# Experts in groups of 128 rows, and an output stage with x loaded ahead and biases added in place

## The edit

Groups have 128 rows, not 256, so that there are 39 groups of one slice each, and weights are gathered for each of them. In the output stage x has six buffers and not four and is loaded as ScalarE is through with a buffer; `yt` has four buffers and not two, VectorE adds the biases to `yt` itself, and this is stored; GpSimd's addition is gone. Four loads of W1 and three of W2 are issued between the stores, a fourth of W2 behind them. The x that was in `accscr` is loaded again in the MLP stage, into the buffer of the gathered rows (`gr`), and added by VectorE. Left out below are wider tables for the sorting, names of semaphores, and the two instructions that fill `gcm`.

```diff
@@ -44,7 +44,7 @@
 
 
 
-GR = 256
+GR = 128
 NGR = (2 * T - NTRU) // GR + NTRU
 NSL = NGR * GR // 128
 NROW = NGR * GR
...
@@ -302,8 +302,8 @@
 
     WoR = at("wo_r", (128, 8 * D), BF16, 64 * KB)
     xnb = [at(f"xnb{i}", (128, D), F32, (160 + 4 * i) * KB) for i in range(2)]
-    xo = [at(f"xo{i}", (128, D), F32, (168 + 4 * i) * KB) for i in range(4)]
-    yt = [at(f"yt{i}", (128, D), F32, (184 + 4 * i) * KB) for i in range(2)]
+    xo = [at(f"xo{i}", (128, D), F32, (168, 172, 176, 180, 56, 60)[i] * KB) for i in range(6)]
+    yt = [at(f"yt{i}", (128, D), F32, (184, 188, 152, 156)[i] * KB) for i in range(4)]
     y16 = [at(f"y16_{i}", (128, D), BF16, (192 + 2 * i) * KB) for i in range(2)]
     junk = at("junk", (128, D), BF16, 200 * KB)
     YN16 = at("yn16", (128, 8 * T), BF16, 0)
...
@@ -421,37 +422,39 @@
                             ).then_inc(st_yg[s % 2], 16)
 
         def xo_load(t):
-            e.dma_start(xo[t % 4][:, :], x_d[t * 128:(t + 1) * 128, :]
-                        ).then_inc(ld_xo[t % 4], 16)
+            e.dma_start(xo[t % 6][:, :], x_d[t * 128:(t + 1) * 128, :]
+                        ).then_inc(ld_xo[t % 6], 16)
 
         for i in range(NPC):
             yg_store(i)
-            if i == P_O[NSL - 3, 1]:
+            if i == P_O[NSL - 2, 1]:
 
                 for t in range(4):
                     xo_load(t)
 
+        e.wait_ge(pe_pv, NST)
+        xo_load(4)
+        xo_load(5)
+
+        def w2_load(i):
+            e.dma_start(W2R[i][:, :], w2_d[i, :, :]).then_inc(ld_w2[i], 16)
+
+
         e.wait_ge(cv_1, 256)
         e.wait_ge(cv_2, 256)
-        e.wait_ge(pe_qk, NST)
         e.wait_ge(pool_y, 40)
-        for i in range(4):
-            k = W1_LATE[i]
-            e.dma_start(W1R[k][:, :], w1_d[i, :, :]).then_inc(ld_w1b, 16)
-
-        def w2_load(i):
-            e.dma_start(W2R[i][:, :], w2_d[i, :, :]).then_inc(ld_w2[i], 16)
-
-
         for t in range(NTT):
-            e.wait_ge(pool_r, t + 1)
-            e.dma_start(acc_d[t * 128:(t + 1) * 128, :], xo[t % 4][:, :]
+            if t < 4:
+                e.dma_start(W1R[W1_LATE[t]][:, :], w1_d[t, :, :]).then_inc(ld_w1b, 16)
+            if t + 6 < NTT:
+                e.wait_ge(act_xn, t + 1)
+                xo_load(t + 6)
+            elif t < 13:
+                w2_load(t - 10)
+            e.wait_ge(dve_xb, t + 1)
+            e.dma_start(acc_d[t * 128:(t + 1) * 128, :], yt[t % 4][:, :]
                         ).then_inc(st_r[t % 4], 16)
-            if 2 <= t and t + 2 < NTT:
-                e.wait_ge(st_r[(t + 2) % 4], 16 * ((t + 2) // 4))
-                xo_load(t + 2)
-        for i in range(4):
-            w2_load(i)
+        w2_load(3)
 
         e.wait_ge(dve_yn, NTT)
         e.wait_ge(pe_yt, NTT)
@@ -467,6 +470,9 @@
                     e.wait_ge(st_out[u % 2], 16 * (u // 2))
                 e.dma_start(ro[u % 2][:, :], acc_d[u * 128:(u + 1) * 128, :]
                             ).then_inc(ld_ro[u % 2], 16)
+                if u >= 1:
+                    e.wait_ge(dve_cb, 3 * u)
+                e.dma_start(gr[:, :], x_d[u * 128:(u + 1) * 128, :]).then_inc(ld_gx, 16)
         e.wait_ge(st_out[0], 16 * (NTT // 2))
         e.wait_ge(st_out[1], 16 * (NTT // 2))
 
...
@@ -536,7 +542,7 @@
 
         def wm_load(g):
             if g >= 2:
-                e.wait_ge(pe_m, P_O[2 * g - 3, 1] + 1)
+                e.wait_ge(pe_m, P_O[g - 2, 1] + 1)
             e.indirect_dma_start(Wm[g % 2][:, :], None, we_d[:, :],
                                  bass.IndirectOffsetOnAxis(ap=wix[:, g:g + 1], axis=0)
                                  ).then_inc(ld_wm[g % 2], 16)
@@ -575,8 +581,8 @@
             k, s, hf = PIECES[i]
             if k == "T" and s + 3 < NSL:
                 xg_load(s + 3)
-            if k == "O" and hf == 1 and s % 2 == 1 and s // 2 + 2 < NGR:
-                wm_load(s // 2 + 2)
+            if k == "O" and hf == 1 and s + 2 < NGR:
+                wm_load(s + 2)
 
         done, ny = 0, 0
         for n in range(NST):
@@ -613,23 +619,19 @@
             done += 1
         y_mul(e, 31)
 
-        for t in range(NTT):
-            e.wait_ge(dve_yt, t + 1)
-            e.wait_ge(dve_xb, t + 1)
-            e.tensor_tensor(xo[t % 4][:, :], xo[t % 4][:, :], yt[t % 2][:, :], ALU.add
-                            ).then_inc(pool_r, 1)
-
         e.wait_ge(pe_b, NTT)
-        for i in range(4, 8):
+        for i in (4, 6, 7):
             w2_load(i)
+        e.wait_ge(st_r[2], 64)
+        e.wait_ge(st_r[3], 64)
+        w2_load(5)
 
         e.wait_ge(st_z, 16)
         e.wait_ge(st_yg[0], 16 * ((NSL + 1) // 2))
         e.wait_ge(st_yg[1], 16 * (NSL // 2))
         e.wait_ge(act_ss, NTT)
         for i in range(2 * NTT):
-            if i:
-                e.wait_ge(dve_cb, i)
+            e.wait_ge(dve_cb, 3 * (i // 2) + 1 + i % 2)
             e.indirect_dma_start(gr[:, :], None, yg_d[:, :],
                                  bass.IndirectOffsetOnAxis(ap=gix[i % 2][:, i // 2:i // 2 + 1],
                                                            axis=0)).then_inc(ld_gr, 16)
@@ -813,14 +815,14 @@
                     e.wait_ge(ld_xg[s % 3], 16 * (s // 3 + 1))
                 else:
                     e.wait_ge(dve_m, P_T[s] + 1)
-                    e.wait_ge(ld_wm[s // 2 % 2], 16 * (s // 4 + 1))
+                    e.wait_ge(ld_wm[s % 2], 16 * (s // 2 + 1))
             if kind == "T":
                 o = (6 + i % 2) * 1024 + k * 128
                 m = e.transpose(psh[:, o:o + 128], XG[s % 3][:, k * 128:(k + 1) * 128],
                                 iden_b[:, :])
             else:
                 m = e.matmul(pb[6 + i % 2][:, 0:512], XGT[s % 2][:, k * 128:(k + 1) * 128],
-                             Wm[s // 2 % 2][:, k * D + hf * 512:k * D + (hf + 1) * 512],
+                             Wm[s % 2][:, k * D + hf * 512:k * D + (hf + 1) * 512],
                              start=(k == 0), stop=(k == 7))
             if k == 7:
                 m.then_inc(pe_m, 1)
@@ -1086,10 +1088,10 @@
 
 
         def y_xn(t):
-            e.wait_ge(ld_xo[t % 4], 16 * (t // 4 + 1))
+            e.wait_ge(ld_xo[t % 6], 16 * (t // 6 + 1))
             if t >= 2:
                 e.wait_ge(dve_yt, t - 1)
-            e.activation(xnb[t % 2][:, :], xo[t % 4][:, :], AF.Identity,
+            e.activation(xnb[t % 2][:, :], xo[t % 6][:, :], AF.Identity,
                          bias=nmr[:, t:t + 1], scale=rstd[:, t:t + 1]).then_inc(act_xn, 1)
 
         def y_norm(t):
@@ -1097,7 +1099,7 @@
             e.wait_ge(dve_yt, t + 1)
             if t >= 2:
                 e.wait_ge(dve_yn, t - 1)
-            e.activation(junk[:, :], yt[p][:, :], AF.Square, accum_out=r2c[:, p:p + 1]
+            e.activation(junk[:, :], yt[t % 4][:, :], AF.Square, accum_out=r2c[:, p:p + 1]
                          ).then_inc(act_ss, 1)
             e.wait_ge(act_ss, t + 1)
             e.activation(r2c[:, 2 + p:3 + p], r2c[:, p:p + 1], AF.Ln,
@@ -1129,11 +1131,10 @@
                 e.wait_ge(pe_o, 4 * b)
             if b == 0 and j == 0:
                 e.wait_ge(dve_yt, NTT - 1)
-            if b == 0 and j == 8:
-                for k in range(4):
-                    e.wait_ge(st_r[k], 64)
             if b == 0 and j == 24:
                 e.wait_ge(dve_yn, NTT)
+                e.wait_ge(st_r[0], 64)
+                e.wait_ge(st_r[1], 64)
             e.activation(H16[j][:, :], pb[j % 4][:, 0:512], AF.Relu).then_inc(act_h, 1)
             if n in (1, 4):
                 y_ev(NTT - 2 + n // 4)
...
@@ -1536,14 +1537,12 @@
             p = t % 2
             e.wait_ge(pe_wo, t + 1)
             e.wait_ge(act_xn, t + 1)
-            if t >= 2:
-                e.wait_ge(pool_r, t - 1)
-                e.wait_ge(act_ss, t - 1)
-                e.wait_ge(dve_yn, t - 1)
+            if t >= 4:
+                e.wait_ge(st_r[t % 4], 16 * (t // 4))
             if t == 1:
                 e.wait_ge(st_yg[0], 16 * ((NSL + 1) // 2))
                 e.wait_ge(st_yg[1], 16 * (NSL // 2))
-            e.tensor_tensor(yt[p][:, :], ps[:, p * 1024:(p + 1) * 1024],
+            e.tensor_tensor(yt[t % 4][:, :], ps[:, p * 1024:(p + 1) * 1024],
                             xnb[p][:, :], ALU.add).then_inc(dve_yt, 1)
 
         def y_norm(t):
@@ -1551,14 +1550,14 @@
             e.wait_ge(act_r2, 2 * (t + 1))
             if t >= 2:
                 e.wait_ge(pe_yt, t - 1)
-            e.scalar_tensor_tensor(y16[p][:, :], yt[p][:, :], r2c[:, 2 + p:3 + p],
+            e.scalar_tensor_tensor(y16[p][:, :], yt[t % 4][:, :], r2c[:, 2 + p:3 + p],
                                    ln2r[:, :], ALU.mult, ALU.mult).then_inc(dve_yn, 1)
 
         def y_biases(t):
             e.wait_ge(pe_b, t + 1)
-            e.wait_ge(act_xn, t + 1)
-            e.wait_ge(ld_xo[t % 4], 16 * (t // 4 + 1))
-            e.tensor_tensor(xo[t % 4][:, :], ps[:, 2048:3072], xo[t % 4][:, :], ALU.add
+            e.wait_ge(act_ss, t + 1)
+            e.wait_ge(dve_yn, t + 1)
```

(35 more changed lines are left out.)

## The computation

```python
def attn(x):                       # x: 2048 x 1024, 16 heads of 64
    xn = rms_norm(x, ln1)
    q, k = unit(xn @ Wq), unit(xn @ Wk)
    v = xn @ Wv
    a = softmax(causal((q @ k.T + rel_bias) * scale))
    y = (a @ v) @ Wo + x
    z = relu(rms_norm(y, ln2) @ W1) @ W2      # hidden size 4096
    return z + y

def ffn(x):                        # 8 true experts, 2 null ones, the best 2 of 10 for a row
    w, sel = top_k(softmax(x @ gw.T + gb), 2)
    w = w * (sel < 8); w = w / sum(w)
    return sum(w[e] * (x @ ew[e] + eb[e]) for e in true experts)

xn = layernorm(x)
out = x + attn(xn) + ffn(xn)
```

## The kernel as it stood

| | |
|---|---|
| median of 3 executions | 1487.53 us (1485.49 to 1488.04) |
| the profiled execution, its own time | 1484.32 us |
| its span, slowest core | 1482.7 us (cores from 1471.8) |
| TensorE busy | 1297.9 us (88%) |
| ScalarE, VectorE, GpSimd busy | 647.5, 515.5, 331.5 us |
| DMA | 200.82 MB, mean 135 GB/s |
| expert matmuls (L822), 736 of them | 212.5 us busy, from 325 to 852 us |
| output stage, last expert matmul to first W1 matmul | 851.6 to 1032.6 us |
| norm of three successive tiles in the chain of waits (L1100) | starts at 988.04, 1000.96 and 1014.14 us |

### Its profile

The page is one execution under the profiler, slowest core; times in us unless marked ns, Lnnn a source line. Parts: engine busy times, 40 slices in busy tenths (PEclk is TensorE's granted clock), DMA queues, the critical chain, the costliest instruction groups (busy, mean ns, idle before and its releaser), DMA issues.

```text
span 1482.7 us, 20891 instructions; the slowest of 8 cores (1471.8 to 1482.7 us)
## 1 busy us (share of the span) xinstructions
PE 1297.9 (88%) x7126; PEld 533.2 (36%) x7126; DVE 515.5 (35%) x615; ACT 647.5 (44%) x1172; POOL 331.5 (22%) x349
## 2 busy tenths in 40 slices
PE   2889999889998999999998875564999999999998
PEld 1444444333332333333332332221444444444443
DVE  4454545744443444354533442224012102102101
ACT  1555666467665676766655432223310310310310
POOL 7355350032222322232321021112111101001000
PEclk9999999899999999999999997765999999999999
DMA  9799999075787776679773452222954203204203
GB/s 195 127 128 146 139 135 124 9 194 159 196 160 195 184 209 187 185 201 216 170 199 121 171 184 86 85 85 71 226 128 129 86 29 123 76 29 128 71 29 100
DMA packets 59208, 200.82 MB, mean 135 GB/s; under 512 B 7178, under 2 KB 9282, under 8 KB 55140
## 3 DMA queue, kind: packets, MB, share of 16 engines
q0 software_dynamic: 34448, 119.03, 40.1%
q1 hardware_dynamic: 24276, 80.44, 16.1%
q10 hardware_dynamic: 384, 0.02, 0.0%
HBM read 196.30 MB, written 70.27 MB: 180 GB/s over the span
## 4 chain that ended last, share of the span: by engine, by line
PE 71%; DVE 8%; issue 7%; DMA 6%; ACT 4%; POOL 3%; ACTq 0%; DVEq 0%; SPq 0%; POOLq 0%
PE ps L954 15%; PE ps L972 15%; PE ps L822 11%; PE ps L792 6%; PE ps L771 6%; PE ps L726 6%; PE ps L797 4%; DMA xo<-x 3%; PE ps L779 3%; DVE yd L1486 2%; POOL xo L619 2%; PE ps L720 2%; PE psh L819 1%; DVE xo L1561 1%; DMA xt<-x 1%
## 5 line engine op out<-in xcount | busy, mean ns | idle before, releaser
L1084 ACT ACTIVATE pt<-ps,fb 128x512 bf16<-128x512 f32 (+3 forms) x640 | 360.1, 621 | 193.4 <-PE ps L779 104.7
L822 PE MATMUL ps<-wm,xgt 128*128 128x512 bf16 x736 | 212.5, 391 | 23.3 <-DVE og L1502 19.4
L954 PE MATMUL ps<-yn,w1r 128*128 128x512 bf16 x1024 | 223.7, 381 | 0.0
L972 PE MATMUL ps<-w2r,h 128*128 128x512 bf16 x1024 | 221.7, 379 | 0.0
L1137 ACT ACTIVATE h<-ps 128x512 bf16<-128x512 f32 x128 | 76.4, 597 | 312.2 <-PE ps L954 312.2
L954 PEld LDWEIGHTS ps<-yn,w1r 128*128 128x128 bf16 x1024 | 100.4, 98 | 122.3 <-issue 3.2
L972 PEld LDWEIGHTS ps<-w2r,h 128*128 128x128 bf16 x1024 | 100.2, 98 | 120.8
L1502 DVE COPY og<-ps 128x512 f32<-128x512 f32 x92 | 62.1, 676 | 233.4 <-PE ps L822 233.2
L792 PE MATMUL ps<-pt,vtl 128*64 128x512 bf16 (+3 forms) x640 | 122.2, 378 | 14.6 <-DVE yd L1486 13.5
L1580 DVE SCALAR_TENSOR_TENSOR ro<-gr,wk,ro 128x1024 f32<-128x1024 f32 x32 | 41.1, 1285 | 239.6 <-DMA gr<-ygscr,gix 140.1
L771 PE MATMUL ps<-q,k 64*128 64x512 bf16 (+3 forms) x640 | 117.7, 364 | 6.0 <-DVE vtl L1197 3.4
(11 more groups left out here) (195 smaller groups left out, 1312.3 us busy)
## 6 DMA issues: line engine op xcount, KB each, us to landing
ygscr<-og SPq DMA_DIRECT2D x46, 512.0 KB
wescr<-ew POOLq DMA_DIRECT2D x64, 256.0 KB, 29.2
xt<-x SPq DMA_DIRECT2D x16, 512.0 KB, 15.8
xo<-x SPq DMA_DIRECT2D x16, 512.0 KB, 4.3
accscr<-xo SPq DMA_DIRECT2D x16, 512.0 KB, 2.9
ro<-accscr SPq DMA_DIRECT2D x16, 512.0 KB, 3.3
out<-ro SPq DMA_DIRECT2D x16, 512.0 KB, 3.3
xnscr<-xr SPq DMA_DIRECT2D x16, 256.0 KB, 12.6
```

The source lines that it names most:

```text
L822: m = e.matmul(pb[6 + i % 2][:, 0:512], XGT[s % 2][:, k * 128:(k + 1) * 128], Wm[s // 2 % 2][:, k * D + hf * 512:k * D + (hf + 1) * 512], ...
L954: i = e.matmul(pb[j % 4][:, 0:512], W1R[k][:, j * 128:(j + 1) * 128], YN16[:, k * T + b * 512:k * T + (b + 1) * 512], start=(k == 0), stop ...
L972: i = e.matmul(pb[4 + (u % 2) * 2 + hf][:, 0:512], H16[hk][:, o * 128:(o + 1) * 128], W2R[hk // 4][:, hk % 4 * D + hf * 512:hk % 4 * D + ( ...
L1084: e.activation(Pt[u % 6][:, q0:512], pb[2 * (n % 2) + j][:, q0:512], AF.Exp, bias=fb[:, h:h + 1]).then_inc(act_exp, 1)
```

## A guess before measuring

The prediction took load latency to bound the output stage and TensorE the attention and MLP stages, with late weight gathers eating attention's gain. Sum: 1487.5 - 80 (output) - 3 (attention) = 1405 us, range 1372 to 1450.

## Timing with the edit

New time over old: 0.9349, so faster.

The changed kernel takes 1392.43 us against 1487.78 us, both medians, 95.4 us less. The ratio is 0.9349, with a 95% interval of 0.9305 to 0.9392.

The account below looks back on a forecast made before the run.

Parts of the forecast that it names:

- 80 us from the output stage: Output stage: 6.3 us per tile instead of about 13, 100 us in all instead of 181, so 80 us less.
- 3 from the attention stage: Attention stage: seven slices fewer could give 32 us, late weights eat nearly all of it, 3 us less.
- nothing from the last one: MLP stage: stays bound by TensorE; each tile's added x load and addition, about 5 us, fit beside 14 us of matmuls.
- The ring: Output stage: a buffer is refilled only after biases, GpSimd's addition, store and new load; ScalarE waits; about 13 us per tile.
- its remainder: Output stage once the ring is cut: 6.3 us per tile, 100 us in all.
- three terms for what is left: Output stage: some 4 us per tile each on ScalarE and VectorE; 4 to 5 on TensorE; transfers 84 us in all.
- about 20 MB at 239 GB/s, 84 us: Output stage: transfers of x, the sums and seven weight pieces, at the rate of a full DMA system.
- 4 to 5 us per tile on that engine: Output stage: estimated TensorE time left per tile at full clock.
- 32 us of saved TensorE work: Attention stage: TensorE is busy 97% of a stretch, so seven slices fewer at 4.6 us each could give 32 us.
- The prediction's way to 1545 us: Attention stage: every gather stretches to 18 us, a slice takes 17, attention grows by 140 us; chance of slower 0.05.

## Review

### Why the prediction was right in its range, and which of its steps missed

**The main cause.** The output stage fell from 181.4 to 78.5 us, 103 us where the cores' mean gain over the whole kernel was 101, and the main cause is that x is loaded ahead. Before, the load of x for tile t+2 was issued behind the store of tile t, and ScalarE, which works in order, had the norm of tile t+1 standing behind the use of that x; so every tile paid for store issue, load, norm, biases and addition in a row, 13 us. In the chain of waits of the kernel before, eleven turns of this kind follow each other, 13.0 us each on average, while the first tiles, whose x had been loaded long before, stand 6.3 us apart. Here is one turn (start, us, what), from addition to addition 12.9 us:

```profile
940.43 2.34 POOL xo L619
942.83 0.32 SPq L448
...
943.24 4.22 DMA xo<-x
...
948.74 1.14 ACT junk L1100 x2
...
951.93 1.23 DVE xo L1561
...
953.30 2.35 POOL xo L619
```

With x four tiles ahead in six buffers and nothing else changed, the stage took 100.4 us and the kernel 1406.4. With the whole change except that x came late again, it took 155.8 us, the kernel 1474.4. The output stage's change without the new groups took 1394.92 us, ratio 0.938; the groups without it 1486.53 us, ratio 0.9996.

**The total came nearer than its terms.** Forecast were 80 us from the output stage, 3 from the attention stage and nothing from the last one. Measured were 103, 9.6 and a loss of 7.4, with another 3.9 lost ahead of the first expert matmul, and the slowest core gained 6 us less than the mean of the cores. Misses of opposite sign cancel in part, and to that extent the forecast of 1405 us beside 1392 was luck; direction and main cause were not.

**The ring was named rightly, its remainder was mis-sized.** The prediction saw that each tile waits for the late x and said what would cut that. It put it down to the buffer, which is refilled only after its own store; there are four buffers, though, and what the chain above shows is the order of issue: the load starts 0.4 us after the store ahead of it was issued, and does not wait for that store to land.

It gave 6.3 us per tile and a gain of 80 us; measured were 4.9 us per tile and 103. Of its three terms for what is left, it went by the transfers: about 20 MB at 239 GB/s, 84 us. That would be 5.3 us per tile, and for the 16 us from there to its 100 it gave no reason. The rate was too low as well. It is that of one core in one stretch of 20 us, at a DMA share of 0.94, and was taken for the most that full DMA engines move. In the same stretch of the same kernel core 2 moved 285 GB/s, and the next 20 us of the core of the 239 show that the share does not say the rate (busy time of the five engines, then granted clock, DMA share, GB/s):

```profile
1060.00:1080.00 20.00, 20.00 (x94) 9.08 (x93) 0.00 (x0) 6.75 (x12) 0.00 (x0) 1.00 1.05 216
```

The changed kernel moved 327 GB/s from 850 to 890 us at a share of 1.01. The HBM page of the Trainium skill (HBM Reference, Specifications (TRN2)) gives about 358 GB/s for each of two cores that stream together; the 327 GB/s seen here lie under it, the 239 far under it. What bounds the stage now is TensorE, busy 73 of 80 us, as the prediction's own 4 to 5 us per tile on that engine had said.

**6.3 us is the time of another ring.** With x ahead but GpSimd's addition and two buffers of `yt` kept, a tile took just 6.3 us, held by that addition (2.36 us) in a turn with three VectorE operations. Biases in place and four buffers of `yt` took it away: from 100.4 to 78.8 us. So x ahead is worth 81 us of the stage and the rest 22, in this order of making the changes; in the other order, with the new groups in place, the rest gave 26 us (181.4 to 155.8) and x ahead 77.

**The clock rose with it.** The granted clock in the stage was 0.70 before, with TensorE busy 44 of 80 us in turns of 13 us, and 0.96 to 1.00 after, with TensorE busy 73 of 80; the late x in the changed kernel put it back to 0.70. TensorE's busy time for one matmul of 512 columns of the Wo product was 359 ns with the late x (56.0 us for 156) and 239 ns in the changed kernel (49.2 us for 206). By these, an estimate, the sixteen of a tile take 5.7 or 3.8 us, so at the lower clock the stage could not have come to 4.9 us per tile. In the turns of 11 to 13 us TensorE is not what a tile waits for; ring and clock changed together in these runs, and the clock's own share of the gain is not shown apart. Without the late x in the last stage, the last block's 256 matmuls took 55.27 us, 215.9 ns each, at a clock of 1.00, which is its level of 2.4 GHz. TensorE: Matmul & The Clock Gate of the Trainium skill (Wait — 56ns, not 53.3ns?) has 215.7 ns for such a matmul at 2.4 GHz, and the trace agrees.

**The groups: right that the gain would be eaten, by the gathers.** The prediction set 32 us of saved TensorE work against late weights and left 3. Attention and experts fell by 9.6 us; alone the groups moved the time not at all, and beside the new output stage they took 8 us off the cores' mean span (1385.3 to 1377.2). With 21 gathers in place of 39, and the same 39 slices, the stage took 488.5 us and not 515.8, and the kernel 1359.8 us: the gathers cost 27 us of the stage. On the core looked at, TensorE waited 26.4 us for weights and then 1.5. On core 0 the gathers' landing went from a median of 12.5 us to 13.0 and the slowest from 13.2 to 20.3, while the DMA share over the stage went from 0.70 to 0.92 on core 3. Whether that traffic or the notice of one slice instead of two is the greater part was not tried. The prediction's way to 1545 us, every gather stretched to 18 us, did not come, as the median stayed at 13.0.

**The last stage: a step that missed.** The prediction let each output tile's load and addition of x, about 5 us, fit beside 14 us of matmuls, and put this stage's change at nothing. The last part grew by 7.4 us (61.2 to 68.6). The addition itself takes 1.2 us; what it has to wait for is the trouble. x and both expert rows pass through the one buffer `gr`, each after the one before is used up, and x goes first. Its load stands on SyncE behind the wait for the store that frees the tile's own buffer, so that the gathers of the expert rows, which had not waited for that store before, now stand behind it too. VectorE works in order as well: it adds one tile's matmul result (L1588), prepares the rows of the tile two further, and only then adds the next result. One such turn, from result to result, took 25.2 us in the last block (1333.16 to 1358.40) and the next 23.2 us, where a tile's matmuls take 13.8 (55.27 / 4). The two turns together, 48.5 us, follow the first tile's result, and the matmuls of the three tiles left take 41.5: the 7 us over are the growth. In the first three blocks nothing of it shows, as the MLP up to the last W1 matmul took 389.1 us before and after. Without x there the last part took 60.2 us, and the kernel 1386.4 us. A buffer of its own for x was not tried.

**What no step covers.** The expert matmuls began 3.9 us later in the changed kernel (mean of the cores), but 2.6 us later too with x loaded ahead alone, whose changes begin only behind the attention stage (324.0 us against 321.4). At most the rest of 1.3 us could be an effect of the change, and these runs do not show it to be one.

### What to carry to other kernels

Write down what a load waits for, and then what stands behind its user on that in-order engine: here a load behind a store, and a norm behind the use of the load, made one ring of 13 us out of work that needs 5. Two more buffers of x, filled two tiles earlier, gave four fifths of the stage's gain before anything was made cheaper. When less TensorE work is bought with more gathers, compare each gather's landing under the new load, and not the old, with the notice that its buffer gives; and before a term is put through a single buffer again, add up the whole turn of that buffer, with every wait that its first user stands behind.

### What the runs showed of the hardware

- The DMA share is not the rate: the kernel before moved 216 GB/s at a share of 1.05 in one stretch of 20 us, the changed kernel 327 GB/s at 1.01 over 40 us.
- Gathers of 2 MB land later where there are more of them: on core 0 after 11.4 us (median; slowest 13.5) with 21 of them in the stage, and after 13.0 us (slowest 20.3) with 39; on core 1 after 9.8 us (slowest 11.6) and 13.5 us (slowest 18.9).
- Waits of TensorE for weights of at most 6.5 us, 26 us over the stage, came with a granted clock of 0.91 from 500 to 600 us on that core, where it was 0.97 with 1.5 us of them.
